# Three reorderings in a fused attention, feed-forward and tree kernel: ancestor matmuls one tree back, denominators of plain blocks on GpSimd, diagonals of the maxima a pass ahead

**Trace summary.** How to read it: one execution, slowest core, us unless ns; L and a number is a source line. 1 busy time by engine, 2 the same in 40 slices (tenths; PEclk the granted TensorE clock), 3 DMA queues, 4 the chain that set the end, 5 groups by cost and what they waited for, 6 DMA issues and landing times.

```text
span 2802.4 us, 33574 instructions; the slowest of 8 cores (2786.3 to 2802.4 us)
## 1 busy us (share of the span) xinstructions
PE 2554.8 (91%) x12400; PEld 1181.1 (42%) x12400; DVE 1381.1 (49%) x1454; ACT 742.8 (27%) x1053; POOL 289.3 (10%) x410
## 2 busy tenths in 40 slices
PE   6999987998889947399999999999999999999998
PEld 3554443544444423144444444444443444444443
DVE  4666644455678517933241302203159656675562
ACT  2443343322222106413233132131221221122110
POOL 1111101222212210000000000000003111211100
PEclk9999998999999979599999999999999999999999
DMA  8555355555455268440225212112440112111210
GB/s 187 168 159 158 128 173 182 202 185 176 162 184 190 103 133 127 72 114 1 90 47 104 69 34 79 46 46 91 79 113 16 68 68 75 39 52 61 76 61 31
DMA packets 137121, 290.59 MB, mean 104 GB/s; under 512 B 41088, under 2 KB 82432, under 8 KB 128768
## 3 DMA queue, kind: packets, MB, share of 16 engines
q1 hardware_dynamic: 92224, 185.14, 20.7%
q0 software_dynamic: 44736, 103.30, 14.7%
HBM read 215.00 MB, written 104.86 MB: 114 GB/s over the span
## 4 chain that ended last, share of the span: by engine, by line
PE 74%; DVE 14%; issue 5%; DMA 3%; ACT 3%; DVEq 0%; POOL 0%; ACTq 0%; SPq 0%; POOLq 0%
PE ff_ph L1091 15%; PE ff_po L1106 14%; PE at_fe L507 10%; PE at_fe L472 9%; PE fg_ps L1465 4%; PE fg_pm L1492 4%; PE fg_po L1492 4%; PE at_fe L458 4%; PE fg_ps L1441 3%; DVE fg_msk L1592 3%; DVE at_dg L759 3%; PE fg_po L1499 2%; PE fg_pm L1499 2%; DVE ff_a L1213 2%; DVE at_ein L726 2%
## 5 line engine op out<-in xcount | busy, mean ns | idle before, releaser
L1106 PE MATMUL ff_po<-ff_sw,ff_hC 128*128 128x512 fp8e4 x2048 | 459.2, 385 | 51.1 <-ACT ff_sw L1175 51.1
L507 PE MATMUL at_fe<-at_fT,at_aT 128*128 128x512 bf16 x2048 | 467.3, 388 | 5.7 <-ACT at_est L554 5.7
L1091 PE MATMUL ff_ph<-ff_xc,ff_sw 128*128 128x512 bf16 x2048 | 450.3, 381 | 24.0 <-ACT ff_hC L1137 20.9
L1106 PEld LDWEIGHTS ff_po<-ff_sw,ff_hC 128*128 128x128 bf16 x2048 | 201.0, 99 | 298.2 <-issue 68.6
L1091 PEld LDWEIGHTS ff_ph<-ff_xc,ff_sw 128*128 128x128 fp8e4 x2048 | 199.9, 98 | 268.2 <-issue 35.4
L507 PEld LDWEIGHTS at_fe<-at_fT,at_aT 128*128 128x128 bf16 x2048 | 202.8, 100 | 248.8 <-issue 28.5
L472 PE MATMUL at_fe<-at_fC 128*128 128x512 bf16 x1152 | 265.0, 387 | 2.0 <-ACT at_fC L608 1.0
L1137 ACT ACTIVATE ff_hC<-ff_ph,ff_b,ff_a 128x512 bf16<-128x512 f32 x256 | 197.3, 776 | 226.6 <-PE ff_ph L1091 226.5
L1465 PE MATMUL fg_ps<-fg_xn,fg_win 128*128 128x512 bf16 x1024 | 232.8, 381 | 0.0
L1526 ACT ACTIVATE fg_acts<-fg_ps,fg_binc 128x512 bf16<-128x512 f32 x128 | 87.5, 687 | 493.0 <-DVE fg_dec L1610 485.9
L1242 DVE RECIPROCAL ff_st<-ff_st 128x1 f32<-128x1 f32 x32 | 5.2, 164 | 392.1 <-ACT ff_st L1143 392.1
(11 more groups left out here) (144 smaller groups left out, 2493.7 us busy)
## 6 DMA issues: line engine op xcount, KB each, us to landing
at_ein<-e_h SPq DMA_DIRECT2D x64, 1024.0 KB, 6.2
e_h<-at_est POOLq DMA_DIRECT2D x72, 512.0 KB, 3.9
at_xt<-x SPq DMA_DIRECT2D x32, 512.0 KB, 6.6
at_xr<-x POOLq DMA_DIRECT2D x32, 512.0 KB, 5.3
x1p_h<-at_xr POOLq DMA_DIRECT2D x32, 512.0 KB, 3.1
ff_xo<-x1p_h SPq DMA_DIRECT2D x32, 512.0 KB, 5.5
x_h<-ff_xo SPq DMA_DIRECT2D x32, 512.0 KB, 2.8
fg_xo<-x_h SPq DMA_DIRECT2D x32, 512.0 KB, 6.1
```

Source lines behind the costliest of these rows:

```text
L507: ins = tensor.matmul(pfe[i % 2][:, n * 512:(n + 1) * 512], aT[s % 2][:, t * 2048 + b * 512 + r * 128:t * 2048 + b * 512 + (r + 1) * 128], ...
L1091: ins = tensor.matmul(ph[r % 2][:], sw1[:, k * T + j * 128:k * T + (j + 1) * 128], xc[:, (q % 2) * 4096 + k * 512:(q % 2) * 4096 + (k + 1) ...
L1106: ins = tensor.matmul(po[i % 2][:, n * 512:(n + 1) * 512], hC[:, j * 512 + s * 128:j * 512 + (s + 1) * 128], sw2[:, j * 1024 + n * 512:j * ...
```

**Timings so far.**

| what | value |
|---|---|
| median of 3 runs | 2803.54 us |
| the profiled execution: its own time | 2803.95 us |
| its span on the slowest core | 2802.4 us |
| TensorE busy over the span | 91% |
| VectorE, ScalarE, GpSimd busy over the span | 49%, 27%, 10% |
| second half of attention | 467.4 to 1008.8 us |
| starts of L523 (denominators turned), passes 0 to 7 | 472.43, 536.45, 602.82, 674.41, 751.79, 821.16, 885.92, 950.80 us |
| VectorE busy from 740 to 815, from 815 to 880, from 880 to 945 us | 53.69, 54.65, 59.56 us |
| GpSimd busy in the same three stretches | 14.80, 13.29, 14.32 us |
| TensorE waiting at L443 for the exponentials of L582, second half of attention | 31.4 us in 8 waits, longest 6.5 us |
| TensorE waiting at L1476 for the masks of L1592 | 16.5 us in 58 waits, longest 0.4 us |

**Task.**

```python
xn = layernorm(x)
# attention: queries, keys and values are one f
f = xn @ W + b
e = f @ f.T + bias(|i - j|)             # 4096 x 4096 for each batch element, symmetric
x = x + softmax(e) @ f + ffn(xn)        # ffn: two binarized matmuls with a gelu between
xn = layernorm(x)
# second layer: rotor scan and 8 decision trees of depth 7
v = xn @ Wv.T                           # cumulated with rotors along the tokens, then @ Wo.T
logits = xn @ W_in.T + b_in             # 8 trees x 255 nodes
# a node counts if the signs of the logits of all its ancestors lead to it
x = x + retrieved @ Wo.T + (silu(logits) * on_path) @ W_out.T
```

**Modification.** Three parts. In the last stage the two ancestor matmuls of a tree stand behind the logits of the next tree, and those of the eighth tree behind the second of the eight tiles of `v_tiles` of the next chunk. In attention GpSimd, instead of VectorE, adds up the four parts of each plain block, in two or three additions, and its program interleaves that with the stores and loads of the output rows; the matmuls that turn the denominators stand after segment 5 instead of 0. VectorE makes the diagonal matrices of the maxima (`spread`) one pass earlier, and the matmul that spreads them stands after segment 0 instead of 1.

```diff
+        def total(s, pos):
+
+            nonlocal n_zp
+            g = 8 * s + pos
+            t = FILL[s][pos][0]
+            first = not any(not FILL[s][p][1] for p in range(pos))
+            n = _n_plain(s) + sum(not FILL[s][p][1] for p in range(pos))
+            c = zc[:, (s % 2) * 512:(s % 2 + 1) * 512]
+            a = aT[s % 2][:, t * 2048:(t + 1) * 2048]
+            gpsimd.wait_ge(act_x, g + 1)
+            if first and s >= 2:
+                gpsimd.wait_ge(pe_z, s - 1)
+            if n:
+                gpsimd.wait_ge(gp_z, n)
+            if s == 0:
+                gpsimd.tensor_add(out=c, in0=a[:, 1024:1536], in1=a[:, 1536:2048]).then_inc(gp_zp, 1)
+                gpsimd.tensor_add(out=zp[:, 0:512], in0=a[:, 0:512], in1=a[:, 512:1024]).then_inc(gp_zp, 1)
+                n_zp += 2
+                gpsimd.wait_ge(gp_zp, n_zp)
+                gpsimd.tensor_add(out=c, in0=c, in1=zp[:, 0:512]).then_inc(gp_z, 1)
+            else:
+                if s == 1 and first:
+                    gpsimd.wait_ge(pe_ct, 7)
+                gpsimd.tensor_add(out=zp[:], in0=a[:, 0:1024], in1=a[:, 1024:2048]).then_inc(gp_zp, 1)
+                n_zp += 1
+                gpsimd.wait_ge(gp_zp, n_zp)
+                if first:
+                    gpsimd.tensor_add(out=c, in0=zp[:, 0:512], in1=zp[:, 512:1024]).then_inc(gp_z, 1)
+                else:
+                    gpsimd.tensor_add(out=zp[:, 0:512], in0=zp[:, 0:512], in1=zp[:, 512:1024]).then_inc(gp_zp, 1)
+                    n_zp += 1
+                    gpsimd.wait_ge(gp_zp, n_zp)
+                    gpsimd.tensor_add(out=c, in0=c, in1=zp[:, 0:512]).then_inc(gp_z, 1)
+
         gpsimd.wait_ge(ld_c, 16 * N_C)
         for q in range(NCH):
             for a in range(q + 1):
...
                     gpsimd.dma_start(out=e_dram[_sb(a, q)][:, h * 1024:(h + 1) * 1024],
                                      in_=est[:, (n % 4) * 1024:(n % 4 + 1) * 1024]).then_inc(st_e[n % 4], 16)
 
+                    if q == NCH - 1:
+                        for pos in range(8):
+                            if 2 * a + h == (11 + 3 * pos) // 2 - 2 * (pos == 7) and not FILL[0][pos][1]:
+                                total(0, pos)
...
+        def row(i):
+            gpsimd.wait_ge(dve_o, i + 1)
+            gpsimd.dma_start(out=x1p_dram[i * 128:(i + 1) * 128, :],
+                             in_=xr[:, (i % 2) * D:(i % 2 + 1) * D]).then_inc(st_o[i % 2], 16)
+            if i and i + 1 < NTT:
+                gpsimd.wait_ge(st_o[(i + 1) % 2], 16 * ((i + 1) // 2))
+                load_r(i + 1)
 
         load_r(0)
         load_r(1)
         gpsimd.wait_ge(ld_b2, 16)
         add_b2(0)
         add_b2(1)
-        for i in range(NTT):
-            gpsimd.wait_ge(dve_o, i + 1)
-            gpsimd.dma_start(out=x1p_dram[i * 128:(i + 1) * 128, :],
-                             in_=xr[:, (i % 2) * D:(i % 2 + 1) * D]).then_inc(st_o[i % 2], 16)
-            if i + 2 < NTT:
-                gpsimd.wait_ge(st_o[i % 2], 16 * (i // 2 + 1))
-                load_r(i + 2)
-                add_b2(i + 2)
+        for s in range(NCH):
+            order = []
+            for pos in range(8):
+                if s + 1 < NCH and not FILL[s + 1][pos][1]:
+                    order.append((3 * pos + 7.5, 0, pos))
+            for r in range(4):
+                order.append((8 * (r + 1) + 0.5, 1, r))
+                if r:
+                    order.append((8 * r + 4.5, 2, r))
+                elif s:
+                    order.append((4.5, 2, 0))
+            for _, kind, n in sorted(order):
+                if kind == 0:
+                    total(s + 1, n)
+                elif kind == 1:
+                    row(4 * s + n)
+                elif 4 * s + n >= 2:
+                    add_b2(4 * s + n)
         for b in range(2):
             gpsimd.wait_ge(st_o[b], 16 * NTT // 2)
     bl.gpsimd(pool_prog)
...
                                                 start=(t == 0 and b == 0), stop=(t == NCH - 1 and b == 3))
                     if t == NCH - 1:
                         ins.then_inc(pe_c, 1)
-                    if seg == 0:
-                        if s == 0:
-                            tensor.wait_ge(dve_te, 2 * _n_turned(1))
-                            turn_cm(7)
-                        tensor.wait_ge(dve_z, _n_plain(s + 1))
+                    if seg == 0 and s == 0:
+                        tensor.wait_ge(dve_te, 2 * _n_turned(1))
+                        turn_cm(7)
+                    if seg == 0 and s + 1 < NCH:
+                        spread_m(s + 1)
+                    if seg == 5:
+                        tensor.wait_ge(gp_z, _n_plain(s + 1))
                         if s == 0:
                             tensor.wait_ge(act_tf, NTT)
                         else:
...
                             ins = tensor.matmul(ptf[1][:, b:b + 1], zc[:, (s % 2) * 512 + b * 128:(s % 2) * 512 + (b + 1) * 128],
                                                 onesf[:, 0:1], start=True, stop=True)
                         ins.then_inc(pe_z, 1)
-                    if seg == 1 and s + 1 < NCH:
-                        spread_m(s + 1)
                     if s + 1 < NCH:
                         for pos in range(8):
                             for h in range(2):
...
                 scalar.wait_ge(dve_sub, np_ + 1)
                 if s >= 2:
                     scalar.wait_ge(pe_c, 4 * (s - 1))
-                    scalar.wait_ge(dve_z, _n_plain(s - 1))
+                    scalar.wait_ge(gp_z, _n_plain(s - 1))
...
-        def total(s, pos):
-
-            g = 8 * s + pos
-            t = FILL[s][pos][0]
-            first = not any(not FILL[s][p][1] for p in range(pos))
-            n = _n_plain(s) + sum(not FILL[s][p][1] for p in range(pos))
-            c = zc[:, (s % 2) * 512:(s % 2 + 1) * 512]
-            a = aT[s % 2][:, t * 2048:(t + 1) * 2048].rearrange("p (b t) -> p t b", b=4)
-            vector.wait_ge(act_x, g + 1)
-            if first:
-                if s >= 2:
-                    vector.wait_ge(pe_z, s - 1)
-                vector.tensor_reduce(out=c, in_=a, op=ALU.add, axis=AX.X).then_inc(dve_z, 1)
-            else:
-                if n_zr[0]:
-                    vector.wait_ge(dve_z, n)
-                vector.tensor_reduce(out=dg2[:], in_=a, op=ALU.add, axis=AX.X).then_inc(dve_zr, 1)
-                n_zr[0] += 1
-                vector.wait_ge(dve_zr, n_zr[0])
-                vector.wait_ge(dve_z, n)
-                vector.tensor_add(out=c, in0=c, in1=dg2[:]).then_inc(dve_z, 1)
-
-        n_zr = [0]
-        dg2 = at("dg2", 512, F32, 188 * K)
...
-                                after(0, pos - 1)
                         if h == 1 and 0 < a < 7:
                             shift(a)
-        after(0, 7)
+        spread(1)
         for s in range(NCH):
             if s == 0:
                 keep_cm(7)
                 shift(7)
-            if s + 1 < NCH:
-                spread(s + 1)
-            inverse(s)
-            order = []
+            order = [(7.0, 2, 0)]
             for pos in range(8):
                 order.append((3 * pos + 5.5, 0, pos))
             for r in range(3):
...
             for _, kind, n in sorted(order):
                 if kind == 1:
                     rows(4 * s + n)
+                elif kind == 2:
+                    inverse(s)
                 elif s + 1 < NCH:
                     item(s + 1, n)
-                    after(s + 1, n - 1)
-            if s + 1 < NCH:
-                after(s + 1, 7)
+            if s + 2 < NCH:
+                spread(s + 2)
...
+        def logits(q, p):
+            x0 = (q % 2) * NKT * 512
+            for half in range(2):
+                j = 2 * p + half
+                if q == 0 and j % 4 == 0:
+                    tensor.wait_ge(ld_win[j // 4], 16)
+                if j >= 4:
+                    tensor.wait_ge(act_s, NTILE * q + j - 3)
+                else:
+                    tensor.wait_ge(act_v, 8 * q + 4 + j + 1)
+                for c in range(NKT):
+                    ins = tensor.matmul(ps[j % 4][:], win[:, c * 2048 + j * 128:c * 2048 + (j + 1) * 128],
+                                        xn[:, x0 + c * 512:x0 + (c + 1) * 512], start=(c == 0), stop=(c == NKT - 1))
+                ins.then_inc(pe_l, 1)
+
+        def ancestors(q, p):
+            tensor.wait_ge(dve_dec, 8 * q + p + 1)
+            for half in range(2):
+                if p:
+                    tensor.wait_ge(dve_msk, NTILE * q + 2 * (p - 1) + half + 1)
+                elif q:
+                    tensor.wait_ge(dve_ev, 4 * q)
+                else:
+                    tensor.wait_ge(ff["dve_t"], NTT)
+                tensor.matmul(pm[:, half * 512:(half + 1) * 512], paths[:, half * 128:(half + 1) * 128],
+                              dec[:, (p % 2) * 512:(p % 2 + 1) * 512], start=True, stop=True).then_inc(pe_m, 1)
+
         tensor.wait_ge(ld_const, 16 * N_CONST)
         for q in range(NCH):
```

(47 more changed lines are left out.)

**Estimate beforehand.** The prediction took TensorE to set the pace, with GpSimd the new limit late in attention. From 2803.5 us it subtracted 33 us for attention and 28 us for the trees, giving about 2743 us, range 2716 to 2778 us.

**After the run.** New time over old: 0.9764, so faster.

The changed kernel took 2738.85 us, the median of 4 runs (2737.55, 2738.1, 2739.59 and 2982.78 us). The ratio to the kernel before, which took 2803.54 us, is 0.9764, 95% interval 0.9745 to 0.9783. The profiled execution of after took 2738.1 us.

The account below looks back on a forecast made before the run.

Parts of the forecast that it names:

- VectorE's reductions hold up the transposes: Second half of attention: TensorE waits 31.4 us for exponentials because VectorE's 3.69 us reductions precede the next subtraction.
- GpSimd becomes the limit in the late passes: Attention: GpSimd needs about 62, 69 and 76 us for 6, 7 and 8 plain blocks, becoming the new limit.
- The sum for passes 4 to 6: Attention: these three passes were to take about 62, 69 and 76 us, as long as GpSimd's work.
- The cost of a block: GpSimd in attention: a plain block adds 4.9 us of additions plus 2.3 us for VectorE's excluding subtraction.
- one wait for a load of x in each pass: GpSimd in attention: one load wait, counted with four b2 additions and the issues as 19 us.
- GpSimd and VectorE exclude each other in additions from SBUF: Attention: the two engines' SBUF additions cannot overlap, so each plain block costs GpSimd 2.3 us more.
- The first wait and the later turning of the denominators give 9 us on top of passes 1 to 6: Attention: the first wait and turning denominators after segment 5 give some 9 us beyond the 24 us of passes 1 to 6.
- The trees: Last stage: with the next tree's logits in between, nearly all of 4.2 us a chunk goes, 28 us over eight chunks.
- the attention term: Attention as a whole: 33 us less, 24 us from passes 1 to 6 and some 9 more.
- The way to slower: Attention: GpSimd's bf16 additions take 8 us a block, not 4.9; kernel about 2818 us; chance of slower 0.06.

**Why the prediction was right.**

The forecast was 2743 us for a measured 2738.85. The main cause of the result is two separate gains on TensorE's path. First, the ancestor matmuls no longer wait for the masks: with this alone the kernel took 2771.9 us against 2807.1, 35 us less. Second, GpSimd instead of VectorE sums the plain blocks: with the sums put back on VectorE and all else kept, the kernel took 2780 us instead of 2739, 41 us more, of which 8 are a loss that the new order of the other work brings while VectorE is loaded. Both mechanisms were in the forecast. That the total came within 4 us is partly luck: several of its terms missed, and the misses offset each other.

*VectorE's reductions hold up the transposes.* Right. The forecast read 31.4 us of waits for exponentials as the price of reductions that stand in front of the next subtraction. With the sums on GpSimd the waits fell to 14.0 us, and with them back on VectorE they were 43.5. A wait can cost more than its length, since the clock is lower after it. In the changed kernel, the longest, 8.23 us of an idle TensorE, ends at 833.89 us, and the stretches behind it read (us, busy time and count of each engine, then PEclk):

```profile
834.70:838.10 3.40, 3.40 (x10) 1.17 (x9) 0.69 (x1) 0.00 (x0) 3.37 (x4) 0.50 1.00 313
840.00:850.00 10.00, 10.00 (x48) 4.56 (x47) 1.94 (x2) 0.00 (x0) 5.32 (x3) 1.00 0.21 88
```

The granted clock is 0.50, 1.2 GHz, for the first segment, whose 8 matmuls take 3.6 us and not 1.9, and 1.00 further on.

*GpSimd becomes the limit in the late passes.* Right: with its second and third addition of most blocks left out, the kernel took 2712 to 2713 us, 26 us less. The sum for passes 4 to 6 was right by luck. They were put at 62, 69 and 76 us and took 66.0, 69.4 and 68.6: 204 for 207, but not 7 us more for each block more. The cost of a block was put at 7.2 us, 4.9 for the additions and 2.3 for the exclusion by a subtraction of VectorE; it was 5.9 with the exclusion in it. This was offset by a term that was too small: one wait for a load of x in each pass, some 5 us by what its 19 us for the rest of a pass leave. The waits were 17.4, 11.4 and 8.3 us, three or four in each of the three passes. The changed program loads a row of x only after the row before it is stored, so GpSimd idled before most rows. With four row buffers instead of two, the kernel took 2722.0 us and passes 4 to 6 59.7, 58.9 and 60.1 us.

How GpSimd's load reaches TensorE the forecast did not say; it let a pass take as long as GpSimd's work for it. The nearest link, TensorE waiting for the last sum, took only 4.2 us in all. The timeline of pass 5 in the changed kernel shows a longer one:

```profile
818.85 2.35 POOL L414 TENSOR_TENSOR at_xr<-at_xr,at_b2bc 128x1024 f32<-128x1024 f32 x1 [0.98 <-DMA at_xr<-x]
...
821.37 1.28 DVE L825 SCALAR_TENSOR_TENSOR at_xr<-at_fe,at_inv,at_xr 128x1024 f32<-128x1024 f32 x1 [8.29 <-POOL at_xr L414]
822.57 6.13 DVE L786 TENSOR_TENSOR at_ein<-at_ein,at_mrow 128x2048 f32<-128x2048 f32 x2
...
825.63 1.91 ACT L657 ACTIVATE at_aT<-at_ein 128x2048 bf16<-128x2048 f32 x1 [10.44 <-DVE at_ein L786]
...
833.89 1.01 PE L503 MATMUL at_tx<-at_ident,at_a 128*128 128x128 bf16 x8 [8.23 <-ACT at_a L642]
```

GpSimd adds the bias b2 to a row of the output (L414) late, behind its sums and a load. VectorE stands 8.29 us at that row (L825), with the subtractions of plain blocks (L786) behind it in its program. ScalarE, idle for 10.44 us, gets its block late, does two plain blocks and a turned one, and TensorE waits 8.23 us at the transposes (L503). Each engine works in the order of its program, so a late addition that nobody needs urgently delayed work that TensorE did need.

*GpSimd and VectorE exclude each other in additions from SBUF.* Right, and in both directions; the last section has the rows.

*The first wait and the later turning of the denominators give 9 us on top of passes 1 to 6.* This step failed. Cut at the matmuls that turn the denominators, which stand five segments later after the change, passes 1 to 6 gained 27.5 us in the traces (24 were forecast). Attention up to its last row gained 27.9, so outside of these passes 0.4 us was gained and not 9. Before the change TensorE waited 10.0 us for the denominators, but 8.0 of them, 6.2 in one wait, lay inside passes 4 to 6, whose new lengths the forecast had already set. The forecast does not say what its 9 us are made of; if they are these waits, most of them were counted twice. What VectorE would wait for in return was not counted. With the new order and the sums left on VectorE, the kernel took about 2780 us where it took 2771.9 with the trees alone, and VectorE stood 25.9 us at the denominators and 21.6 us at rows of x. With the diagonals a pass ahead alone, it took 2776.3 us, so by the medians they make half of this loss or more, though that difference is within the noise of the runs.

*The trees.* Right in mechanism, and too small in size: 28 us were forecast, 38.6 us is the difference of the last stages in the two traces, and 35.3 us with the trees alone. The forecast read 4.2 us a chunk, and eight times that is 34, not 28: some 6 us were lost in its own sum. Each chunk from the third on gained 4.2 us (2755.47 - 2223.59 us before against 2690.53 - 2183.71 us after, 25.1 us over six chunks), which is what the forecast read. The term that it lacked is the first chunk: from its first logits to its first output matmul it fell from 55.3 to 45.5 us, since TensorE before had waited 4.28 us there for the first decision, with slow matmuls behind it, and afterwards had the second tree's logits to do.

So the attention term was some 5 us too large and the trees' 7 to 11 too small, and the total was 4 us off, closer than either.

*The way to slower*, 8 us of GpSimd for a block before any exclusion, did not come. The three additions of a block take 2.12, 1.26 and 1.26 us where nothing holds them up, 4.6 us for the 4.9 of the forecast, and 5.9 us in the mean.

**What to carry to other kernels.**

A small pair of matmuls that waits for another engine is worth moving behind the next independent group even where each wait is only 0.3 us; the whole distance to gapless steps, here 0.61 us a tree over 56 trees, is what it returned. Work handed to an idle engine is paid for by everything that this engine also delivers: look at which instruction of a third engine stands behind its other products, and load their inputs early before the engine is filled (17 us here). Moving a result later to spare its consumer a wait moves the wait to whoever needs the next product (VectorE's wait for the turned denominators went from 1.0 to 25.9 us while it had the sums), so count both sides. And a wait that lies inside a stretch whose new length is already in the sum is not a gain of its own.

**What the runs showed of the hardware that was not expected.**

GpSimd's and VectorE's additions with two SBUF inputs alternate, each whole. The timeline of both engines in pass 6 of the changed kernel, with ScalarE's exponentials (L657), each of which starts when a subtraction (L786) is done:

```profile
891.32 2.12 POOL L370 TENSOR_TENSOR at_zp<-at_aT 128x1024 f32<-128x1024 bf16 x1
891.54 1.28 DVE L825 SCALAR_TENSOR_TENSOR at_xr<-at_fe,at_inv,at_xr 128x1024 f32<-128x1024 f32 x1 [8.92 <-POOL at_xr L414]
892.74 9.41 DVE L786 TENSOR_TENSOR at_ein<-at_ein,at_mrow 128x2048 f32<-128x2048 f32 x3
893.59 3.14 POOL L376 TENSOR_TENSOR at_zp<-at_zp 128x512 f32<-128x512 f32 x1
895.80 1.91 ACT L657 ACTIVATE at_aT<-at_ein 128x2048 bf16<-128x2048 f32 x1 [11.06 <-DVE at_ein L786]
896.87 3.13 POOL L379 TENSOR_TENSOR at_zc<-at_zc,at_zp 128x512 f32<-128x512 f32 x1
...
899.08 1.91 ACT L657 ACTIVATE at_aT<-at_ein 128x2048 bf16<-128x2048 f32 x1 [1.37 <-DVE at_ein L786]
900.14 3.99 POOL L370 TENSOR_TENSOR at_zp<-at_aT 128x1024 f32<-128x1024 bf16 x1
902.35 1.91 ACT L657 ACTIVATE at_aT<-at_ein 128x2048 bf16<-128x2048 f32 x1 [1.37 <-DVE at_ein L786]
```

Alone, L786 takes 2.28 us, L376 and L379 1.26 us each. Here each of the two additions took 3.13 or 3.14 us. They ended at 896.73 and 900.00 us, and the exponentials that wait for the second and the third subtraction started 2.35 us behind each, at 899.08 and 902.35: a whole subtraction lies between the end of an addition and that start, so the two engines took turns and did not run side by side at a lower rate. Three subtractions and the two additions between them, each at its time alone, come to 9.4 us, and VectorE's three took 9.41; that match is a rough one, since the first subtraction is on record from 0.70 us before the L370 ahead of it ended. L825, which takes one input from PSUM and one from SBUF, ran its usual 1.28 us beside GpSimd's L370. The Trainium skill, "SBUF — State Buffer", section "SBUF: two separate sides", says that the pair of ports is "an exclusive lock, not a bandwidth split", held for a whole instruction by whichever starts first, and that VectorE's operation takes part if it has two SBUF inputs and GpSimd's reads SBUF. The trace agrees, on both kinds of instruction.

An addition of 128x512 float32 took GpSimd 1.26 us and VectorE 0.69 us, 1.8 times as long; one of 128x1024 took GpSimd 2.35 us with float32 inputs and 2.12 us with bfloat16 inputs. The Trainium skill, "GPSIMD Engine Reference", section "4.1 Engine selection", gives about twice as slow for two inputs; the trace, with its 1.8, agrees roughly. Three such additions (5.9 us a block with the exclusion in them) took longer than the one reduction of 3.69 us and the addition of 0.69 us on VectorE that they replace, and the kernel was faster all the same.
